# Token rows split into fp16 halves before the scatter, and loaded by a transposing DMA

**Trace summary.** One profiled execution on the slowest core, in us unless ns is written; L12 is line 12 of the kernel. 1 busy time (PEld: TensorE's weight loads), 2 busy tenths in 40 slices (PEclk: granted clock), 3 DMA queues, 4 the chain that ended last, 5 costly groups with the idle time before them and its releaser, 6 DMA issues.

```text
span 613.6 us, 14022 instructions
## 1 busy us (share of the span) xinstructions
PE 532.2 (87%) x3756; PEld 446.6 (73%) x3756; DVE 495.6 (81%) x1460; ACT 358.3 (58%) x730; POOL 388.6 (63%) x401
## 2 busy tenths in 40 slices
PE   7769888989898999552999999999999999999970
PEld 7457666767676777431999998888888888888850
DVE  6995997898989889840555569999998999999996
ACT  5535747575747465511666666666666666666650
POOL 1077757777777777773000477777777767777773
PEclk9969989999999999975999999999999999999995
DMA  9999995878796453565366799999999999999984
GB/s 310 418 393 387 400 364 207 308 275 303 281 322 226 155 189 134 201 137 177 121 202 196 243 324 332 330 341 335 339 341 328 345 329 326 346 344 336 337 261 153
DMA packets 128713, 174.78 MB, mean 285 GB/s; under 512 B 12290, under 2 KB 113410, under 8 KB 127746
## 3 DMA queue, kind: packets, MB, share of 16 engines
q1 hardware_dynamic: 104706, 108.29, 52.0%
q0 software_dynamic: 18432, 50.36, 24.8%
q10 hardware_dynamic: 5504, 15.24, 6.6%
HBM read 81.56 MB, written 92.27 MB: 283 GB/s over the span
## 4 chain that ended last, share of the span: by engine, by line
PE 57%; DVE 28%; POOL 5%; issue 5%; DMA 2%; ACT 2%; POOLq 0%; DVEq 0%; ACTq 0%; SPq 0%
PE ps L765 23%; PE ps L753 9%; PE ps L785 8%; POOL slots_d L433 5%; PE ps L662 4%; DVE w_all L964 4%; PE ps L775 4%; PE ps L654 4%; PE ps L670 4%; DVE work L1056 3%; DVE stats L805 2%; DVE xnT L858 1%; DVE top L841 1%; DVE acc L1039 1%; DVE mx L984 1%
## 5 line engine op out<-in xcount | busy, mean ns | idle before, releaser
L451 POOL DMA_INDIRECT early<-slots_d,slot_at x192 | 197.7, 1030 | 125.9 <-PE ps L775 63.4
L433 POOL DMA_INDIRECT slots_d<-early,slot_at x192 | 188.8, 983 | 90.2 <-issue 57.6
L765 PE MATMUL ps<-w_all,work 128*128 x1344 | 166.3, 274 | 0.0
L765 PEld LDWEIGHTS ps<-w_all,work 128*128 128x128 f16 x1344 | 130.6, 98 | 15.7
L1056 DVE SCALAR_TENSOR_TENSOR work<-ps,work 128x512 f16<-128x512 f32 x112 | 76.7, 685 | 42.6 <-ACT work L582 42.6
L785 PE MATMUL ps<-w_all,work 128*128 x672 | 91.7, 273 | 1.2 <-DVE work L1069 1.2
L753 PE MATMUL ps<-ident,work 128*128 128x128 f32 x448 | 70.0, 279 | 21.4 <-DMA work<-slots_d 16.2
L589 ACT ACTIVATE work<-ps 128x256 f32<-128x256 f32 x112 | 43.0, 384 | 75.4 <-PE ps L765 75.4
L582 ACT ACTIVATE work<-ps 128x512 f16<-128x512 f32 x112 | 66.5, 594 | 24.5 <-PE ps L753 24.3
L1039 DVE SCALAR_TENSOR_TENSOR acc<-early,wk,acc 128x256 f32<-128x256 f32 x160 | 77.2, 483 | 3.6
L611 ACT ACTIVATE early<-ps 128x512 f32<-128x512 f32 x112 | 66.9, 597 | 17.6 <-PE ps L785 17.6
(11 more groups left out here) (147 smaller groups left out, 741.8 us busy)
## 6 DMA issues: line engine op xcount, KB each, us to landing
work<-slots_d SPq DMA_DIRECT2D x112, 256.0 KB
slots_d<-early SPq DMA_DIRECT2D x112, 256.0 KB, 4.4
slots_d<-pad SPq DMA_DIRECT2D x7, 3072.0 KB, 21.9
w_all<-in_wexp ACTq DMA_DIRECT2D x7, 1536.0 KB, 9.9
slots_d<-work SPq DMA_DIRECT2D x1, 5120.0 KB, 19.4
s_all<-in_x SPq DMA_DIRECT2D x8, 512.0 KB, 6.2
ysh_d<-work ACTq DMA_DIRECT2D x8, 512.0 KB, 6.7
early<-ysh_d SPq DMA_DIRECT2D x32, 128.0 KB
```

Source lines behind the costliest of these rows:

```text
L433: pool.indirect_dma_start(slots_d[:, :], bass.IndirectOffsetOnAxis(ap=slot_at[:, at:at + 1], axis=0), xn[b % XN_RING][:, t, :], None).then ...
L451: pool.indirect_dma_start(gath[:, at % GATH_RING, :], None, slots_d[:, :], bass.IndirectOffsetOnAxis(ap=slot_at[:, rank_of(at):rank_of(at) ...
L765: mm = pe.matmul(ps[:, 2 + p % 2, h * 2 * I:(h + 1) * 2 * I], xT[p % 2][:, x_low, h, k, :], w16[:, bass.ds(at + (w_low * WEXP + k * 2 * I) ...
```

**Old kernel.**

| | before |
|---|---|
| median of 3 runs | 614.37 us |
| the profiled execution | 615.52 us |
| its span in the profile | 613.6 us |
| TensorE matmul busy | 532.2 us (87%) |
| VectorE busy | 495.6 us (81%) |
| ScalarE busy | 358.3 us (58%) |
| GpSimd busy | 388.6 us (63%) |
| moved by DMA | 174.78 MB, mean 285 GB/s |

**Computes.**

```python
xn = layernorm(x)
q, k, v = xn @ Wq, xn @ Wk, xn @ Wv
s = (softmax(q.T @ k / sqrt(8)) @ v.T).T @ Wo          # per batch, 256 x 256 weights
scores = softmax(xn @ gate.T)                          # 32 experts in 8 groups
# best 3 groups, best 6 experts in them, weights renormalised to a sum of 1
y = sum_e combine[:, e] * ((silu(xn @ w1[e].T) * (xn @ w3[e].T)) @ w2[e].T)
shared = (silu(xn @ sw1.T) * (xn @ sw3.T)) @ sw2.T
out = x + s * silu(y + shared)
```

**Patch.** A row is split into two fp16 halves (high and low, together again 1 KB) in stage one, once, by split_high on ScalarE and split_low on VectorE, and the halves are scattered as one row. In stage two a transposing DMA loads each pair of tiles straight in the layout that the up-projection reads. TensorE's turn_rows, ScalarE's high_rows and VectorE's low_rows are gone. The ring of xn has 2 places and a ring of 2 for the split rows is new; some work buffers share space. The gathers have no bounds check any more. A load now waits for the up-projection of the pair that used its place, where it waited for the transposes.

```diff
-XN_RING = 3
+XN_RING = 2
+        slots16_d = slots_d.bitcast(F16)
+        split_0 = carve(TB * H)
+        split = [v.rearrange("p (t c) -> p t c", t=TB) for v in (split_0, part(4608, 1024))]
+        split16 = [v.bitcast(F16).rearrange("p (t s c) -> p t s c", t=TB, s=2) for v in (split_0, part(4608, 1024))]
-        slot = part(0, RING * H, RING)
+        xT = part(0, RING * H).bitcast(F16).rearrange("p (k c n) -> p k c n", k=DEEP, c=2 * HC)
...
-                    sp.wait_ge(s_eT_ps, p - DEEP + 1)
-                sp.dma_start(slot[:, 2 * k:2 * k + 2, :], rows_of_pair(p)).then_inc(s_slot[k], 16)
+                    sp.wait_ge(s_eab_ps, p - DEEP + 1)
+                sp.dma_start_transpose(xT[:, k], slots16_d[p * (2 * P):(p + 1) * (2 * P), :]).then_inc(s_slot[k], 16)
...
-                pool.wait_ge(s_xn, b * TB + TB)
+                pool.wait_ge(s_split, b + 1)
...
-                                                xn[b % XN_RING][:, t, :], None).then_inc(s_disp[b % XN_RING], 16)
+                                                split[b % XN_RING][:, t, :], None).then_inc(s_disp[b % XN_RING], 16)
...
-                                        bass.IndirectOffsetOnAxis(ap=slot_at[:, rank_of(at):rank_of(at) + 1], axis=0),
-                                        bounds_check=SLOTS - 1, oob_is_err=False).then_inc(s_gath[at % GATH_RING], 16)
+                                        bass.IndirectOffsetOnAxis(ap=slot_at[:, rank_of(at):rank_of(at) + 1], axis=0)
+                                        ).then_inc(s_gath[at % GATH_RING], 16)
...
+            def split_high(b):
+                act.wait_ge(s_xn, b * TB + TB)
+                if b >= XN_RING:
+                    act.wait_ge(s_disp[b % XN_RING], 16 * BATCH_ROWS * (b // XN_RING))
+                act.activation(split16[b % XN_RING][:, :, 0, :], xn[b % XN_RING], ACT.Copy, scale=X_UP).then_inc(s_split_hi, 1)
...
                 weights_of_rows(b)
+                if not last:
+                    split_high(b + 1)
...
-            in_steps((high_rows, 2, PAIRS), (silu, 1, PAIRS), (gate, -BEHIND, GATHER_PAIRS), (turned_hidden, 0, PAIRS),
+            in_steps((silu, 1, PAIRS), (gate, -BEHIND, GATHER_PAIRS), (turned_hidden, 0, PAIRS),
...
-            in_steps((turn_hidden, 0, PAIRS), (expert_out, -1, PAIRS), (turn_rows, 3, PAIRS), (hidden, 2, PAIRS))
+            in_steps((turn_hidden, 0, PAIRS), (expert_out, -1, PAIRS), (hidden, 2, PAIRS))
...
+            def split_low(b):
+                dve.wait_ge(s_split_hi, b + 1)
+                for t in range(TB):
+                    ins = dve.scalar_tensor_tensor(split16[b % XN_RING][:, t, 1, :], xn[b % XN_RING][:, t], X_UP,
+                                                   split16[b % XN_RING][:, t, 0, :], ALU.mult, ALU.subtract)
+                ins.then_inc(s_split, 1)
...
                 route(b + 1)
+                split_low(b + 1)
                 if b >= 1:
                     low_weights(b - 1)
...
-            in_steps((sums, -BEHIND, GATHER_PAIRS), (low_rows, 2, PAIRS), (hidden_rows, 1, PAIRS), (low_hidden, 0, PAIRS))
+            in_steps((sums, -BEHIND, GATHER_PAIRS), (hidden_rows, 1, PAIRS), (low_hidden, 0, PAIRS))
```

More of the change, by code:

```diff
@@ L119, in chunks @@
             return v.rearrange("p (c n) -> p c n", c=c)
-        xn = [chunks(carve(TB * H), TB) for _ in range(XN_RING)]
+        split_0 = carve(TB * H)
+        xn = [chunks(carve(TB * H), TB) for _ in range(XN_RING)][::-1]
         xnT = [chunks(carve(HC * S)) for _ in range(2)]
         w_q, w_k, w_vT, w_o, sw2 = (chunks(carve(HC * H)) for _ in range(5))
-        raw_at = (2 * TB * H, 2 * HC * S + XN_RING * TB * H + 5 * HC * H)
+        raw_at = (XN_RING * TB * H, 2 * HC * S + (1 + XN_RING) * TB * H + 5 * HC * H)
         raw_last = [early[:, at:at + HALF * WEXP].rearrange("p (e c) -> p e c", e=HALF) for at in raw_at]
@@ L139, in part @@
             return chunks(work[:, at:at + n], c) if c else work[:, at:at + n]
[L140 to L143, removed]
+        g_s, a_s, p_s = (part(512 * k, 512, HC) for k in range(3))
+        r_s, m_s = a_s, p_s
+        silu_s = [part(1536 + 512 * k, 512) for k in range(2)]
+        hT_s = part(2560, 1024, HC)
+        y_s = part(3584, 1024, TB)
+        split = [v.rearrange("p (t c) -> p t c", t=TB) for v in (split_0, part(4608, 1024))]
+        split16 = [v.bitcast(F16).rearrange("p (t s c) -> p t s c", t=TB, s=2) for v in (split_0, part(4608, 1024))]
         mx, nmx, rsum, rinv = (sb(n, [P, HC]) for n in ("mx", "nmx", "rsum", "rinv"))
-        slot = part(0, RING * H, RING)
+        xT = part(0, RING * H).bitcast(F16).rearrange("p (k c n) -> p k c n", k=DEEP, c=2 * HC)
         at = RING * H
-        xT = [part(at + 2 * H * k, 2 * H).bitcast(F16).rearrange("p (s h c n) -> p s h c n", s=2, h=2, c=HC)
-              for k in range(2)]
-        at += 4 * H
         silu_e, h_e = ([part(at + (2 * n + k) * 2 * I, 2 * I, 2) for k in range(2)] for n in range(2))
@@ L159, in gated_attention_moe @@
         w_packed = early[0:1, at:at + WORDS]
-        assert at + WORDS <= GATH_RING * H <= XN_RING * TB * H + HC * S
-        at = XN_RING * TB * H + HC * S
+        assert at + WORDS <= GATH_RING * H <= (1 + XN_RING) * TB * H + HC * S
+        at = (1 + XN_RING) * TB * H + HC * S
         y_e = early[:, at:at + RING * H].rearrange("p (k c) -> p k c", k=DEEP)
@@ L244, in gated_attention_moe @@
         s_pads = sems("s_pads", B)
+        s_split_hi, s_split = sem("s_split_hi"), sem("s_split")
         s_disp = sems("s_disp", XN_RING)
@@ L260, in gated_attention_moe @@
         s_slot = sems("s_slot", DEEP)
-        s_eT_ps, s_eab_ps, s_ehT_ps, s_ey_ps = (sem(n) for n in ("s_eT_ps", "s_eab_ps", "s_ehT_ps", "s_ey_ps"))
-        s_eThi, s_eT, s_esilu, s_eh = (sem(n) for n in ("s_eThi", "s_eT", "s_esilu", "s_eh"))
+        s_eab_ps, s_ehT_ps, s_ey_ps = (sem(n) for n in ("s_eab_ps", "s_ehT_ps", "s_ey_ps"))
+        s_esilu, s_eh = (sem(n) for n in ("s_esilu", "s_eh"))
         s_ehThi, s_ehT, s_ey = (sem(n) for n in ("s_ehThi", "s_ehT", "s_ey"))
@@ L330, in _ @@
             sp.wait_ge(s_h, (B - 1) * HC + 1)
-            sp.wait_ge(s_disp[2], 16 * BATCH_ROWS * 2)
+            sp.wait_ge(s_split, B - 1)
+            sp.wait_ge(s_g_ps, (B - 1) * HC)
             sp.wait_ge(s_at, 2 * (B - 1))
@@ L342, in _ @@
             sp.wait_ge(s_tables, 16)
-            for k, n in enumerate((3, 3, 2)):
-                sp.wait_ge(s_disp[k], 16 * BATCH_ROWS * n)
+            for k in range(XN_RING):
+                sp.wait_ge(s_disp[k], 16 * BATCH_ROWS * (B // XN_RING))
             sp.wait_ge(s_at, 2 * B)
@@ L466, in normal @@
                 if b >= XN_RING:
-                    act.wait_ge(s_disp[b % XN_RING], 16 * BATCH_ROWS * (b // XN_RING))
+                    act.wait_ge(s_split, b - XN_RING + 1)
                     act.wait_ge(s_g_ps, (b - XN_RING + 1) * HC)
@@ L570, in _ @@
             gate_scores(0)
+            split_high(0)
             gram(0)
@@ L575, in _ @@
                 batch(b)
[L578 to L583, removed]
             def silu(p):
@@ L745, in weights_at, with hidden @@
                 return ((word >> (16 * (n // 3) + FIELD * (n % 3))) & (E - 1)) * (2 * WEXP)
-            def turn_rows(p):
-                if p >= 1:
-                    pe.wait_ge(s_eT, p)
+            def hidden(p):
                 pe.wait_ge(s_slot[p % DEEP], p // DEEP * 16 + 16)
[L751 to L758, removed]
                 if p >= 2:
@@ L764, in hidden @@
                         for n, (x_low, w_low) in enumerate(SHARED):
-                            mm = pe.matmul(ps[:, 2 + p % 2, h * 2 * I:(h + 1) * 2 * I], xT[p % 2][:, x_low, h, k, :],
+                            mm = pe.matmul(ps[:, 2 + p % 2, h * 2 * I:(h + 1) * 2 * I], xT[:, p % DEEP, x_low * HC + k, h * P:(h + 1) * P],
                                            w16[:, bass.ds(at + (w_low * WEXP + k * 2 * I), 2 * I)],
@@ L1021, in _ @@
             route(0)
+            split_low(0)
             spread_root(1)
@@ L1052, in finish @@
                 dve.tensor_tensor(o_l[k], g_l[k], x_l[k], ALU.add).then_inc(s_o, 1)
[L1054 to L1058, removed]
             def hidden_rows(p):
```

**After the run.** The kernel now needs 7.2% more time.

| | before | after |
|---|---|---|
| median time | 615.25 us (10 runs) | 660.38 us (10 runs) |
| ratio, 95% interval | | 1.072 [1.068, 1.075] |
| the profiled execution | 615.52 us | 662.43 us |
| its span | 613.6 us | 660.6 us |
| TensorE matmul busy | 532.2 us | 520.8 us |

The account below looks back on a forecast made before the run. It took TensorE alone to bound the first 22 expert pairs, a full DMA share and GpSimd's gathers the other 90, and VectorE's chain the attention stage: 614.4 + 11 - 10 + 23 = 638 us, range 598 to 695.

Parts of the forecast that it names:

- the three places: Attention stage 11 us longer, first 22 pairs of the expert stage about 10 us shorter, other 90 pairs 23 us longer.
- the first 22 pairs: Expert stage before the gathers, 290 to 340 us: TensorE alone sets the pace, four fewer matmuls per pair gain about 10 us.
- its 2.68 us: Expert stage: matmul time of a pair, 24 matmuls, of which a sixth, 0.45 us, was to go.
- The DMA share is already full: Expert stage with gathers: DMA share 1.01 at 333 GB/s, so removing matmuls and evictions is worth little there.
- the other 90 pairs: Expert stage with gathers: little gained from less engine work, 23 us lost to the transposing load, between 0 and 69.
- the rival of the forecast: Expert stage: transposing costs nothing extra, GpSimd sets the pace, 15 us less, kernel 600 us; faster by over 0.5% had 0.24.
- the 2.57 that it had as the limit: Expert stage, in the rival: GpSimd's two gathers per pair, 2 x (0.98 + 0.30) = 2.57 us.
- The price of the transposing load: Expert stage: a 256 KB load costs a third more, 0.26 us; over 90 pairs 23 us, between 0 and 69.
- the 0.77 of the forecast: Expert stage: the plain load of 256 KB takes 0.77 us of all DMA engines at this rate.
- The attention stage, +11 us: Attention stage: the split adds four low parts to VectorE's chain, 1.34 us a batch, 11 us in eight.

**Why the prediction was right, and where its steps were off.**

The forecast was 638 us with a range of 598 to 695 and a chance of 0.70 for slower. The kernel took 660.4 us against 615.3, 7.2% slower, inside the range. The direction and the three places were right. That the number came within 22 us owes something to luck: in the expert stage two errors, told below, pulled opposite ways. The main cause is the transposing load: with it alone put back to a plain load in 1 KB packets the kernel took 603.9 us, 56.5 us less, and was faster than the kernel before.

**What the change takes away.** Forecast: 10 us gained in the first 22 pairs, where TensorE alone sets the pace, through four fewer matmuls. From the first load to the first gather it was 8.1 us (60.9 to 52.7). At full clock, from 330 to 360 us, a pair went from 2.59 to 2.26 us, 0.33 us less where the forecast had 0.45: its 2.68 us were the mean of a stretch that began at a lower clock (0.98 over the whole of it). The first load took 3.8 us until it released TensorE, where it had taken 2.7.

**"The DMA share is already full", so that the other 90 pairs gain little.** This step failed. The kernel before had a share of 1.01 at 333 GB/s beside a TensorE that was busy all the time, and TensorE was the limit. With the new layout and a plain load the engines moved 381 GB/s at 1.07, and a pair took 2.39 us. From the first load to the end this kernel took 307.2 us of its span, against 330.1 in the kernel before: 22.9 us gained where the forecast had 10. So the rival of the forecast, 600 us if transposing costs nothing extra, was a fair account of everything but the load: between 400 and 580 us two gathers took 2.6 us, near the 2.57 that it had as the limit.

**The price of the transposing load, +0.26 us (bounds 0 and 0.77).** This is the term that was mis-sized. The packets' records say 0.91 us of all 16 engines per load, above the upper bound; in time the load cost 56.5 us, where the sum had 23. It has two parts: the load has 1056 packets instead of 272 (a kernel with a plain load of 1024 packets of 256 B took 618.5 us, 15 us more than with 1 KB), and turning itself (42 us more again, 660.4). Over the pairs with gathers the kernel lost 40.9 us against the kernel before. The plain load took 0.78 us (its 256 packets at 319 us / 104,706 packets x 16 = 48.8 ns each on one of 16 engines), near the 0.77 of the forecast, which at 333 GB/s should read 0.79. So the transposing load took 0.78 + 0.91 = 1.69 us of all engines, or 155 GB/s beside the other transfers. The Trainium skill, "Advanced Engine Details and Errata", section "X-Bar Transpose (TRN2)", says that "TRN2 transpose DMAs are as fast as regular DMAs"; here they were not, by 56.5 us, and the measurement decides. The Trainium skill, "DMA: Bandwidth & Descriptors", section "Latency and other measured facts", has 261 GB/s for the transposes of one kernel, by which a load of 256 KB takes an estimated 1.0 us; the 1.69 us here don't agree with it.

**What the forecast left out: the sync queue.** A transposing load holds the queue that issues it for 1.26 us at least and 1.55 in the median, where a plain one held it 0.47. Stores, the output's transfers and the next loads stand behind it in order. Holding the queue in a similar way without turning (one tiny DMA per load, 0.97 us in the median) cost 20 us, 638.9 against 618.5. Halving the stores' bytes, with every issue kept, gave back 18.5 us (641.9 against 660.4). So both bear on the pace, the queue's hold and the engines' time, and the 42 us of turning are put down to both. Since full engines also lengthen an issue, and a tiny DMA's issue lengthened too, the runs don't give the shares.

**The attention stage, +11 us.** Measured +14.4. The split's 1.34 us per batch stands on VectorE's chain as forecast. Missing was the clock: with the split TensorE waits over 2 us instead of 0.8, and in three batches the next sixteen 128x256 products took 5.41 us at a granted clock of 0.68, where they took 3.72 us at 1.00 in the kernel before. That granted clock is a mean of the two levels, 1.2 and 2.4 GHz. The five such groups between 80 and 227 us took 26.7 us together, against 20.3 in the kernel before. That they lie on the path shows in the seven kernels with this same attention stage, the changed one and six variants of its expert stage: where the five took 23.7 us, the first load began at 294.5 us, and where they took 26.9, at 298.4, so the +14.4 is itself uncertain by 3 us or so. The length of the wait alone doesn't decide: after waits of 1.4 us and less all such groups took 3.7 us, after waits of about 2 us some did and most took 5.4. With most of the split cut from the third batch on, the expert stage began 6.8 us earlier (3.4 against the earliest of the seven) and two of those three groups were back at 3.72 us. Little more could come of it, because GpSimd's scatters then ran almost without a break, one every 1.28 us: a second limit of this stage that the forecast left out. In the whole time the 6.8 us didn't show (658.8 us).

**What to carry to other kernels.**

A busy share of the DMA engines near 1 beside an engine that never waits doesn't say that both are limits: judge a transfer by the rate that other stretches reach. Price a transposing DMA by three things before trading TensorE's transposes for it: the packets that it is cut into, the engines' time per packet, and how long it holds the queue that issues it, with all that stands behind it in that queue. A sync queue without gaps doesn't tell whether its own issues or full engines hold it; halving the bytes of the stores with the same issues and adding an issue with hardly any bytes tell more. A piece of VectorE work put on a chain that TensorE waits for costs its own time and may cost TensorE's clock after the wait.

**What the runs showed of the hardware.**

- A transposing load of 256 KB had 1024 packets of 256 B and 32 of 4 bytes, took 1.69 us of all 16 DMA engines by the packets' records (plain: 0.78 us in 1 KB packets, 1.16 us in 256 B packets), and held the issuing queue 1.23 to 8.4 us. A packet of 256 B took 25.8 ns in it and 18.0 ns in a plain load.
- Moving the stores beside it to ScalarE's queue made the kernel 17% slower than the one before (719 us, against 660 us with all on the sync queue), and the rate fell from near 290 to 210 to 231 GB/s. The Trainium skill, "DMA: Bandwidth & Descriptors", section "Issuing engines are not separate DMA queues", says that issuing from several engines will only save the sequencer's time. Here it cost 59 us.
- A DMA of a single 256 B row held the sync queue for 0.59 us in the median where three stood in a row, no less than the load of 256 KB (0.47 us).
- Leaving the bounds check out of a gather of 128 rows made it 56 ns shorter (974 against 1030 ns).
